# A four-layer graph network: node stage of two transposes and two products, moments taken in neighbouring stages

## The diff under test

The node stage transposes the row's two halves of 128 columns and multiplies each by a block-diagonal 128 by 128 matrix; the first of them, blockqw, is new and holds WQ and one copy of the vector weight. The row that is stored has its columns in a new order, which the edge stage reads. X is fetched at the end of the first stage's fetches. Its moments are taken in setup, on VectorE, after the walk's tables are handed to TensorE; the third moments are taken in the link stage after brk. The weights of the second block and of queries, keys and values are fetched in the stage of the second moments, which is left as the only one of its kind.

```diff
 edges_in, sync
+                e.dma_start(k["X"][:, :, :], d["x"].rearrange("(n p) c -> p n c", p=P)).then_inc(k["x_in"], 16)
 setup, sync
-                e.dma_start(k["X"][:, :, :], d["x"].rearrange("(n p) c -> p n c", p=P)).then_inc(x_in, 16)
-                e.wait_ge(x_in, 16)
 setup, scalar
                 e.activation(norm[:, :], norm2[:, :], ACT.Sqrt).then_inc(sqrt_ok, 1)
+                e.wait_ge(var_ok, 1)
+                e.activation(root[:, :], var[:, :], ACT.Sqrt).then_inc(root_ok, 1)
 setup, vector
                 e.engine_nop().then_inc(walk, 1)
+                e.wait_ge(k["x_in"], 16)
+                for i in range(NT):
+                    x = e.bn_stats(stats[:, i, :], k["X"][:, i, :])
+                link(x)
+                for i in range(NT):
+                    x = e.bn_aggr(k["mv"][:, i, :], stats[:, i, :])
+                link(x)
+                e.tensor_scalar_add(var[:, :], k["mv"][:, :, 1], 1e-5).then_inc(var_ok, 1)
                 e.wait_ge(walk_pe, 4)
...
-                e.tensor_scalar_mul(k["WQ"][:, :], ps_o[0:64, 192:256], SQ3 * TP)
+                e.tensor_scalar_mul(k["blockqw"][0:64, 0:64], ps_o[0:64, 192:256], SQ3 * TP)
+                e.tensor_scalar_mul(k["blockqw"][64:128, 64:128], ps_o[64:128, 256:320], TP)
...
+                e.wait_ge(root_ok, 1)
+                e.reciprocal(k["rstd"][:, :], root[:, :])
 moments, sync (the stage of the second moments)
+                e.dma_start(k["w_lns"][:, :, :], d["lnsT"].rearrange("(c p) n -> p c n", p=P)).then_inc(k["lns_in"], 16)
+                e.dma_start(k["b_lns"][:, :], d["lns_b"].to_broadcast([P, D])).then_inc(k["lns_in"], 16)
+                e.dma_start(k["wqkv"][:, :, :], d["wqkv"].rearrange("(c p) n -> p c n", p=P)).then_inc(k["qkv_in"], 16)
+                e.dma_start(k["bqkv"][:, :], d["bqkv"].to_broadcast([P, 768])).then_inc(k["qkv_in"], 16)
 nodes0, tensor
-                    e.transpose(ps_t[:, j % 2, 0:128], row[:, j, 64:192], k["ident"][:, :])
-                    e.transpose(ps_t[0:64, j % 2, 128:256], row[:, j, 192:256], k["ident"][:, :])
-                    e.transpose(ps_t[0:64, j % 2, 256:384], row[:, j, 0:64], k["ident"][:, :]).then_inc(t_ps, 1)
+                    for c in range(2):
+                        x = e.transpose(ps_t[:, j % 2, c * P:(c + 1) * P], row[:, j, c * P:(c + 1) * P], k["ident"][:, :])
+                    x.then_inc(t_ps, 1)
...
-                    e.matmul(ps_y[:, b, 0:128], tt[:, b, 0:128], k["blockww"][:, :], start=True, stop=True)
-                    e.matmul(ps_y[:, b, 128:192], tt[0:64, b, 128:256], k["blockww"][0:64, 0:64], start=True, stop=True)
-                    e.matmul(ps_y[:, b, 192:256], tt[0:64, b, 256:384], k["WQ"][:, :], start=True, stop=True).then_inc(y_ps, 1)
+                    e.matmul(ps_y[:, b, 0:P], tt[:, b, 0:P], k["blockqw"][:, :], start=True, stop=True)
+                    e.matmul(ps_y[:, b, P:2 * P], tt[:, b, P:2 * P], k["blockww"][:, :], start=True, stop=True).then_inc(y_ps, 1)
 nodes0, scalar
-                    e.activation(tt[:, b, 0:128], ps_t[:, b, 0:128], ACT.Copy)
-                    e.activation(tt[0:64, b, 128:384], ps_t[0:64, b, 128:384], ACT.Copy).then_inc(t_sb, 1)
+                    e.activation(tt[:, b, :], ps_t[:, b, 0:2 * P], ACT.Copy).then_inc(t_sb, 1)
 links, vector (ScalarE takes the root at its end, VectorE the reciprocal)
                 e.tensor_tensor(brk[:, :], k["key"][:, :], ps_p[:, :], ALU.not_equal).then_inc(brk_ok, 1)
+                for i in range(NT):
+                    x = e.bn_stats(stats[:, i, :], k["X"][:, i, :])
+                link(x)
+                for i in range(NT):
+                    x = e.bn_aggr(k["mv"][:, i, :], stats[:, i, :])
+                link(x)
+                e.tensor_scalar_add(var[:, :], k["mv"][:, :, 1], 1e-5).then_inc(var_ok, 1)
                 e.wait_ge(made, 14)
...
 build
-            moments(nc, k, "mom0")
             nodes0(nc, d, k)
...
-        moments(nc, k, "mom1")
...
+            moments(nc, k, "mom1", d)
             lns(nc, d, k)
-            moments(nc, k, "mom2")
             links(nc, d, k)
```

More of the change, by code:

```diff
@@ L319, in setup @@
         dst1 = m.sb("dst1", [P, 512])
-        w_in, x_in = m.sem("w_in"), m.sem("x_in")
+        w_in = m.sem("w_in")
+        stats, var, root = m.sb("stats", [P, NT, 6]), m.sb("var", [P, NT]), m.sb("root", [P, NT])
+        var_ok, root_ok = m.sem("var_ok"), m.sem("root_ok")
         made, iota_ok = m.sem("made"), m.sem("iota_ok")
@@ L326, in setup @@
         with nc.Block() as block:
-            @block.sync
-            def _(e):
-                e.dma_start(k["X"][:, :, :], d["x"].rearrange("(n p) c -> p n c", p=P)).then_inc(x_in, 16)
-                e.wait_ge(x_in, 16)
             @block.scalar
@@ L349, in _ @@
                 e.memset(k["blockww"][:, :], 0.0).then_inc(made, 1)
+                e.memset(k["blockqw"][:, :], 0.0).then_inc(made, 1)
                 e.wait_ge(made, 2)
@@ L384, in _ @@
                 e.wait_ge(iota_ok, 1)
-                e.wait_ge(made, 7)
+                e.wait_ge(made, 8)
                 link(e.scalar_tensor_tensor(ends[:, :], ps_r[:, 0:ET], 1.0, k["iota"][:, 0:ET], ALU.add, ALU.add))
@@ L479, in _, with moments @@
                 e.matmul(ps_o[:, 256:320], pair(3), W["u10"], start=True, stop=True).then_inc(pe3, 1)
-def moments(nc, k, tag):
+def moments(nc, k, tag, d):
     with ExitStack() as ctx:
@@ L490, in moments, with _ @@
         with nc.Block() as block:
+            @block.sync
+            def _(e):
+                e.dma_start(k["w_lns"][:, :, :], d["lnsT"].rearrange("(c p) n -> p c n", p=P)).then_inc(k["lns_in"], 16)
+                e.dma_start(k["b_lns"][:, :], d["lns_b"].to_broadcast([P, D])).then_inc(k["lns_in"], 16)
+                e.dma_start(k["wqkv"][:, :, :], d["wqkv"].rearrange("(c p) n -> p c n", p=P)).then_inc(k["qkv_in"], 16)
+                e.dma_start(k["bqkv"][:, :], d["bqkv"].to_broadcast([P, 768])).then_inc(k["qkv_in"], 16)
             @block.vector
@@ L518, in nodes0 @@
         row = m.sb("row", [P, RB, T0W])
-        tt = m.sb("tt", [P, 2, 384])
+        tt = m.sb("tt", [P, 2, 2 * P])
         ps_t = m.ps("ps_t", [P, 2, 512])
@@ L718, in scalar_sum @@
                     for t in range(GT):
-                        x = e.scalar_tensor_tensor(o0[:, t, :], G[:, b % GB, t, 448:512], cols(k["s2"], g * GT + t, 1), four(ps_p[b % 2])[:, t, 0:64],
+                        x = e.scalar_tensor_tensor(o0[:, t, :], G[:, b % GB, t, 256:320], cols(k["s2"], g * GT + t, 1), four(ps_p[b % 2])[:, t, 0:64],
                                                    ALU.mult, ALU.add)
@@ L890, in vectors @@
                     for t in range(GT):
-                        x = e.activation(ring[:, b * GT + t, D:RW], G[:, b % GB, t, 256:448], ACT.Identity, scale=enr[:, b % 2, t:t + 1])
+                        x = e.activation(ring[:, b * GT + t, D:RW], G[:, b % GB, t, 320:512], ACT.Identity, scale=enr[:, b % 2, t:t + 1])
                     x.then_inc(u_ok, 1)
@@ L930, in lns @@
         m = Mem(nc, ctx, "lns")
-        w = m.sb("w", [P, 2, D])
+        w, bias, loaded = k["w_lns"], k["b_lns"], k["lns_in"]
         wa = m.sb("wa", [P, 2, D])
         ws = m.sb("ws", [P, 2, D], BF16)
-        bias = m.sb("bias", [P, D])
         xn = m.sb("xn", [P, 2, D])
@@ L947, in lns @@
         ab_ok, wabs_ok = S("ab_ok"), S("wabs_ok")
-        loaded, wa_ok, ws_ok, xn_ok, t_ps, at_ok, st_ok, y_ps, g_ps, sg_ok, o_ok, o2_ok, x_ok = (S(n) for n in (
-            "loaded", "wa_ok", "ws_ok", "xn_ok", "t_ps", "at_ok", "st_ok", "y_ps", "g_ps", "sg_ok", "o_ok", "o2_ok", "x_ok"))
+        wa_ok, ws_ok, xn_ok, t_ps, at_ok, st_ok, y_ps, g_ps, sg_ok, o_ok, o2_ok, x_ok = (S(n) for n in (
+            "wa_ok", "ws_ok", "xn_ok", "t_ps", "at_ok", "st_ok", "y_ps", "g_ps", "sg_ok", "o_ok", "o2_ok", "x_ok"))
         with nc.Block() as block:
[L951 to L956, removed]
             @block.gpsimd
@@ L2042, in build @@
         m = Mem(nc, ctx, "k")
-        k = {}
+        k = {"x_in": m.sem("x_in"), }
         for name, shape, dt in (("X", [P, NT, D], F32), ("iota", [P, 512], F32), ("ident", [P, P], F32),
@@ L2052, in build @@
             m0 = Mem(nc, c0, "l0")
-            for name, shape in (("r", [P, ET, 3]), ("s2", [P, ET]), ("WH", [P, 128]), ("WO", [P, 128]), ("WQ", [64, 64]),
+            for name, shape in (("r", [P, ET, 3]), ("s2", [P, ET]), ("WH", [P, 128]), ("WO", [P, 128]), ("blockqw", [P, P]),
                                 ("LSC2", [P, SC0]), ("blockww", [P, P])):
@@ L2081, in build @@
             k["bqkv"] = lent[:, 2 * 768:3 * 768]
+            k["w_lns"] = lent[:, 3 * 768:3 * 768 + 2 * D].rearrange("p (c n) -> p c n", c=2)
+            k["b_lns"] = lent[:, 3 * 768 + 2 * D:3 * 768 + 3 * D]
+            k["lns_in"] = m1.sem("lns_in")
+            moments(nc, k, "mom1", d)
             lns(nc, d, k)
-            moments(nc, k, "mom2")
             links(nc, d, k)
```

## The program it belongs to

```python
x = x + L0_gnn(layernorm(x), edge_attr_3, ...)   # first block, on edges
x = x + L0_ffn(layernorm(x), weight, bias)       # second block, per node
x = x + L1_gnn(layernorm(x), Wq, bq, ..., dst)   # third block: attention on edges
x = x + L1_ffn(layernorm(x), ...)                # fourth block: experts

def layernorm(x, eps=1e-5):
    return (x - mean(x)) / sqrt(var(x) + eps)

# first block: features are 64 scalars and 64 vectors of 3
s0, s1 = lin(x0[src], x1[src], ls0, ls1)
h0, h1 = lin(*fctp(s0, s1, sh1, tp1...), lh0, lh1)
o0, o1 = fctp(h0, h1, sh1, tp2...)     # scalar and vector parts of a message
# second block: out = sign(sign(x) @ sign(w).T) * exp(logsumexp(log|x| + log|w|)) + bias
```

## Baseline

| what | value |
| --- | --- |
| median of 3 runs | 2040.49 us (2039.88 to 2042.3) |
| the profiled execution's own time, its span | 2043.35 us, 2041.6 us |
| busy: TensorE, VectorE, ScalarE, GpSimd | 1648.0, 1547.8, 1081.9, 1192.1 us |
| TensorE's granted clock from 72 to 160 us, from 904 to 925 us | 0.50, 1.00 |
| VectorE's period of a node tile at the stage's start, by the timeline | 1.13 us |
| VectorE's idle time ahead of line 1230 in the link stage | 2.53 us, until TensorE's line 1186 |

### One profiled run, no edit

One profiled execution on the slowest core, in us unless ns is written; L12 is line 12 of the kernel. 1 busy time (PEld: TensorE's weight loads), 2 busy tenths in 40 slices (PEclk: granted clock), 3 DMA queues, 4 the chain that ended last, 5 costly groups with the idle time before them and its releaser, 6 DMA issues. The chain is left out here.

```text
span 2041.6 us, 37101 instructions
## 1 busy us (share of the span) xinstructions
PE 1648.0 (81%) x8728; PEld 1337.8 (66%) x8729; DVE 1547.8 (76%) x3830; ACT 1081.9 (53%) x3883; POOL 1192.1 (58%) x1235
## 2 busy tenths in 40 slices
PE   1687999999999999946977877777777774779996
PEld 0466877878878888823545656556556552679996
DVE  4636888999989998777457999999999998632221
ACT  0136888888888888523135444444444430534443
POOL 0008887788877888100037776777777752056774
PEclk9557999999999999967988999999999997589998
DMA  3035555555555555100346666666666663448885
GB/s 93 26 114 161 152 157 150 156 154 162 156 153 153 152 164 153 35 31 0 137 134 201 187 179 181 174 176 172 176 176 176 176 168 124 143 132 200 207 206 107
DMA packets 123048, 298.80 MB, mean 146 GB/s; under 512 B 19927, under 2 KB 46966, under 8 KB 122742
## 3 DMA queue, kind: packets, MB, share of 16 engines
q0 software_dynamic: 76672, 229.81, 41.4%
q1 hardware_dynamic: 45078, 66.86, 10.2%
q10 hardware_dynamic: 1120, 0.23, 0.1%
HBM read 267.57 MB, written 30.20 MB: 146 GB/s over the span
## 5 line engine op out<-in xcount | busy, mean ns | idle before, releaser
L1277 POOL DMA_INDIRECT att_G<-vq,k_src_s x424 | 456.8, 1077 | 257.5 <-issue 113.0
L665 POOL DMA_INDIRECT edges_G<-tab,k_src_i x400 | 402.6, 1006 | 242.9 <-SPq L648 131.6
L1445 PE MATMUL att_ps_a<-att_G,k_X 128*128 128x264 f32 x848 | 223.0, 408 | 78.5 <-DVE att_G L1352 78.5
L796 PE MATMUL edges_ps_a<-edges_ring,edges_hot 128*128 x848 | 255.9, 383 | 2.2 <-DVE edges_hot L609 2.2
L1445 PEld LDWEIGHTS att_ps_a<-att_G,k_X 128*128 128x128 f32 x848 | 157.5, 195 | 122.4 <-DVE att_G L1352 96.3
L1406 PE MATMUL att_ps_k<-l_K,att_hotT 128*128 x848 | 210.7, 392 | 26.6 <-ACT att_hotT L1481 15.2
L797 PE MATMUL edges_ps_a<-edges_ring,edges_hot 128*128 x848 | 207.2, 326 | 0.0
L1481 ACT ACTIVATE att_hotT<-att_ps_t 128x512 f32<-128x512 f32 x106 | 63.3, 597 | 265.2 <-PE att_ps_t L1398 265.2
L742 DVE TENSOR_TENSOR l_acc<-l_acc,edges_ps_a 128x256 f32 x424 | 174.8, 412 | 36.9 <-PE edges_ps_a L797 31.7
L1406 PEld LDWEIGHTS att_ps_k<-l_K,att_hotT 128*128 128x128 f32 x848 | 155.9, 194 | 56.0 <-issue 38.0
L1361 DVE TENSOR_TENSOR l_acc<-l_acc,att_ps_a 128x264 f32 x424 | 177.6, 419 | 19.3 <-DVE l_acc L1361 12.8
(11 more groups left out here) (369 smaller groups left out, 3646.5 us busy)
## 6 DMA issues: line engine op xcount, KB each, us to landing
l_acc<-in_W SPq DMA_DIRECT2D x56, 512.0 KB, 4.5
att_G<-vq,k_src_s POOLq DMA_INDIRECT x424, 3.7
tab<-nodes_row SPq DMA_DIRECT2D x25, 256.0 KB, 2.0
edges_G<-tab,k_src_i POOLq DMA_INDIRECT x400, 3.7
vq<-qkv_row SPq DMA_DIRECT2D x25, 256.0 KB, 2.0
l_W<-in_W SPq DMA_DIRECT2D x1, 4096.0 KB
k_X<-in_x SPq DMA_DIRECT2D x1, 3200.0 KB
xs<-k_X SPq DMA_DIRECT2D x1, 3200.0 KB, 11.8
```

The lines of the kernel that those rows point to most:

```text
L665: e.indirect_dma_start(out=G[:, b, j, :], out_offset=None, in_=d["tab0"], in_offset=bass.IndirectOffsetOnAxis(ap=cols(k["src_i"], g * GT + ...
L796: e.matmul(ps_a[j][:, 0:D], hot[:, b % 2, j, :], cols(flat, slot, D), start=True, stop=False)
L1277: e.indirect_dma_start(out=G[:, (g % NB) * GT + j, :], out_offset=None, in_=d["vq"], in_offset=bass.IndirectOffsetOnAxis(ap=k["src_s"][:, ...
L1445: e.matmul(ps_a[s % 4][:, 0:A], hot[:, g % 12, j, :], G[:, (g % NB) * GT + j, 0:A], start=True, stop=True).then_inc(sum_ps, 1)
```

## Timing with the edit

Faster: a run takes 2.5% less time than it did.

The changed kernel takes 1989.92 us (median of 4 runs, 1989.09 to 1993.63) against 2041.39 us before (4 runs): a ratio of 0.9748, 95% interval 0.9734 to 0.9762, 51.5 us less. The forecast was 1996 us, with 1985 to 2004 as range.

The account below looks back on a forecast made before the run. The prediction took a single path from start to end, with the long edge and expert stages unchanged, so savings come off almost whole. Gains 10.9 + 1 + 19 + 5 + 8 = 44 us gave 1996 us, range 1985 to 2004.

Parts of the forecast that it names:

- Node stage: Node stage, limited by TensorE: two transposes and two products take two thirds of 2.31 us, 1.54 us a tile; gain 19 us.
- The clock, assumed at half: TensorE in the node stage: clock stays at half; denser streaming could raise it, VectorE's pace then giving some 9 us more.
- First moments and the early fetch of X: Setup: statistics fit VectorE's 10.58 us idle wait, gain 10.9 us; input fetch no longer competes with small weight fetches, 1 us.
- Earlier fetch of the second block's weights: Start of the second block: the 5.71 us wait for the fetch shrinks to a stage start of 0.7; gain 5 us.
- moments moved into the link stage: Second moments: a stage of 11.6 us goes, link stage waits hide about 7 of 10.6 us of statistics; gain 8 us.
- The way to the other side: Edge stage: half clock kept some 100 us longer gives back 50 us, ending at 2047 us; chance of slower 0.02.

## Afterwards

### Why the time fell by more than was forecast

The main cause of the gain is the node stage: from its first instruction to the first gather of the edge stage it went from 63.11 to 34.10 us, 29 of the 54.2 us between the two profiled executions (51.5 between the medians). The reason is that its products no longer mix heights: before, two products of 64 rows stood among operations of 128 rows. With the new node stage alone the old kernel took 2010.33 us against 2040.05; with three transposes and three products as before, but the two short products filled up to 128 rows with zeros, it took 2009.45. The saving of one transpose and one product, which the change looks like, was worth nothing that can be seen beside it, since VectorE's 1.14 us a tile limits both.

- **Node stage, forecast 19 us, measured 29: the step that failed.** The forecast took two of three operations as two thirds of the old 2.31 us, 1.54 us a tile, and assumed that TensorE's clock stays at half. At half clock the new tile takes 1.28 us: in the old one, weight loads at a change between 128 and 64 rows had started late (0.78 and 0.66 us after the load before, where loads of one height follow each other in 0.32 to 0.43 us), so the short products were dearer than full ones and dropping them saved more than their share. 0.26 us over 25 tiles are 6.5 us of the miss. The sign stood in the old trace, in 0.23 us of idle time ahead of the load of each tile's first short product, for which the profile shows no engine that was waited for.
- **The clock, assumed at half: failed.** It rose from 0.50 to 1.00 some 7 us into the stage, and VectorE then set the pace. The forecast had named this as possible, for some 9 us more at VectorE's pace, which with its 19 comes near the 29; but it left it out of the sum, and most of those 9 us came from the cheaper tile at half clock and not from the rise. For the changed form the rise itself is worth little more: from 1.28 to 1.14 us over some 20 tiles, about 3 us. For three products of full height it was worth more, from 1.80 us to VectorE's pace. In the old form the clock stayed at 0.50 through some 58 us in which TensorE was listed as busy. With idle products ahead of the old stage, so that it was entered at full clock, the clock was back at 0.50 some 2 us later, the stage took 63.1 us, and the kernel 2041.88 us (one execution).
- **First moments and the early fetch of X, forecast 10.9 + 1, measured 10.4.** The statistics went into VectorE's wait as forecast: from the first of setup's tables that comes out of TensorE's products to the node stage 11.0 us were gained. The 1 us for the fetch had the wrong sign: setup began 3.1 us later with the fetch in the stage ahead of it, and the shorter wait of the square root for its weights made up for 2.7 of that. With the fetch back in setup the node stage began 1.15 us earlier.
- **Earlier fetch of the second block's weights, forecast 5, measured 4.97; moments moved into the link stage, forecast 8, measured 7.82.** Both held. The statistics in the link stage were hidden by its waits only in part, as the forecast had it: a stage of 11.6 us went, and the link stage became 3.7 us longer.
- **The way to the other side**, an edge stage that stays at half clock for 100 us longer and so makes the kernel slower, didn't happen: by windows of 5 us its clock was back at 1.00 some 38 us after the first gather, where it had been some 35 us before, and the stage with the addition took 731.91 us against 732.14.

The median fell by 51.5 us against 44 forecast, the profiled span by 54.2. Of the 10.2 us between 44 and 54.2, the node stage gave 10 more and the stretch from queries and keys on 2.3, which no run explains; the start fell short by 1.5 and the second block by 0.6. The time stayed in the range, which reaches 11 us below 1996; that this was enough for a tile whose cost and clock were both taken wrongly is in part luck.

### What to carry to other kernels

In a stage of small products, look for idle time ahead of TensorE's weight loads that the profile puts down to no other engine, and for neighbouring products of different heights, that is, of different numbers of rows; filling the short ones up to 128 rows with zeros gave 30 us here without any other change to the products. Do not scale a stage by the number of operations: time each kind by the step from one start to the next. An operation put into a wait is free as far as the wait reaches, but a fetch that is started early can hold up the end of the stage that starts it.

### What the runs showed of the hardware

- A product of 64 rows and 64 columns between operations of 128 rows cost more than one of 128 rows and 128 columns: 0.48 and 0.56 us from start to start against 0.42 to 0.43, all at half clock. In an unbroken row such products of 64 rows took 0.42 to 0.43 us each.
- Busy time in the profile doesn't tell the clock: 20.00 of 20.00 us at 0.50 with mixed heights, 19.99 of 20.00 at 1.00 with one height. The Trainium skill, "TensorE: Matmul & The Clock Gate", section "What's actually happening", has the clock follow how busy TensorE has been; here the busy share that the profile lists was the same at both levels, so this share can't be read as that. Whether the low height of the short products, or the late loads, kept the clock down in the old form stays open: filling up the rows took away both at once.
- The first stage ended later with a fetch in it that none of its instructions waits for: setup's first VectorE instruction came at 18.13 us with the fetch of 3200 KB at the end of that stage, and between 14.4 and 15.2 us in the kernels without it. The fetch went out at 2.69 us and landed after 14.3 us, at about 17.0, so the stage seems to have waited for it; what holds it is not shown.
